# A two-layer transformer kernel on eight cores: one loop of layer 0 skewed by a tile, PSUM banks of the K/V loop separated, a third weight buffer

### Which function is being tuned?

```python
# layer 0
xn = layernorm(x)
s = causal_attention(xn)               # 32 query heads, 8 KV heads of 64
out = (xn @ W0) * scale                # W0 is 2048 x 2048
v_norm = maximum(norm(out), 1e-7)
out = out * (tanh(v_norm) / (v_norm + 1e-7))
o_norm = maximum(norm(out), 1e-7)
out = out * minimum(0.99 / o_norm, 1.0)
x = x + s * silu(out)
# layer 1
xn = layernorm(x)
q = relu(xn @ Wq) / sqrt(128); k = relu(xn @ Wk) / sqrt(128)   # 16 heads of 128
v = xn @ Wv; u = silu(xn @ Wu)
kv = k.T @ v                           # per head, over all tokens, no softmax
s = (srms_norm(q @ kv) * u) @ Wo
g = silu(moe(xn))                      # 8 experts of 1792, top 2, and a shared one
x = x + s * g
```

### What was edited?

Three things are changed. In `phase_p2` the chain of tile tt-1 is listed after the products and evictions of tile tt, and the last chain follows the loop. In the K/V loop K, V and the products `k.T @ v` get two banks each (0 and 1, 2 and 3, 4 and 5), where K and V had shared a bank. In the second loop of `phase_p4` there are three `wp` buffers, and a panel's buffer is its number modulo 3.

```diff
-        for tt in range(NT):
+        def p2_chain(tt):
             sl = tt % 2
...
-            (loads of s_ and x_, four mm_group, four evictions: moved, see below)
             em.op("scalar", "activation", o2[sl][:, :], o_[sl][:, :], AF.Square,
                   r=(Bo[sl],), w=(Bo2[sl],))
...
             em.dma("qsync", x1_scr[tt * 128:(tt + 1) * 128, :], x_[sl][:, :],
                    r=(Bx[sl],), w=(Bx1_scr,))
+
+        for tt in range(NT):
+            sl = tt % 2
+            em.dma("qsync", s_[sl][:, :], s_scr[tt * 128:(tt + 1) * 128, :],
+                   r=(Bs_scr,), w=(Bs[sl],))
+            em.dma("qsync", x_[sl][:, :], x_h[tt * 128:(tt + 1) * 128, :],
+                   w=(Bx[sl],))
+            for kc in range(4):
+                bank = (tt * 4 + kc) % 4
+                em.mm_group(
+                    pb[bank][0:128, 0:512],
...
+                    r=(Bxn, Bw0), w=(Bpb[bank],))
+                em.op("vector", "tensor_tensor",
+                      o_[sl][:, kc * 512:(kc + 1) * 512],
...
+            if tt > 0:
+                p2_chain(tt - 1)
+        p2_chain(NT - 1)
...
         def kv_op(pidx):
...
-            ob = 2 + pidx % 2
+            ob = 4 + pidx % 2
...
             em.mm_group(
-                pb[sl][0:128, 256:512],
+                pb[2 + sl][0:128, 0:256],
...
-                r=(Bxn, Bwv[wsl_]), w=(Bpb[sl],))
-            em.op("scalar", "copy", vt_[sl][:, :], pb[sl][0:128, 256:512],
-                  r=(Bpb[sl],), w=(Bvt[sl],))
+                r=(Bxn, Bwv[wsl_]), w=(Bpb[2 + sl],))
+            em.op("scalar", "copy", vt_[sl][:, :], pb[2 + sl][0:128, 0:256],
+                  r=(Bpb[2 + sl],), w=(Bvt[sl],))
...
-        for i in range(2):
+        for i in range(3):
             t_, b_ = arena.alloc("wp4", [128, DC * 512], BF16); wp.append(t_); Bwp.append(b_)
...
                 for np8 in range(8):
-                    sl = np8 % 2
+                    sl = np8 % 3
                     load_np(wp[sl], Bwp[sl], W_s, np8, 256)
...
             for np8 in range(4):
-                sl = np8 % 2
+                sl = np8 % 3
                 load_np(wp[sl], Bwp[sl], Wos, np8, 512)
```

More of the change, by code:

```diff
@@ L608, in phase_p2 @@
             cc = stp[:, 18:19]; mlt = stp[:, 19:20]
[L609 to L624, removed]
             em.op("scalar", "activation", o2[sl][:, :], o_[sl][:, :], AF.Square,
@@ L662, in phase_p2 @@
                    r=(Bx[sl],), w=(Bx1_scr,))
+        for tt in range(NT):
[8 more added lines that the diff above has]
+                    pb[bank][0:128, 0:512],
+                    [(xn_ft[:, dc * T + tt * 128:dc * T + (tt + 1) * 128],
+                      w0sb[:, dc * D + kc * 512:dc * D + kc * 512 + 512])
+                     for dc in range(DC)],
+                    r=(Bxn, Bw0), w=(Bpb[bank],))
+                em.op("vector", "tensor_tensor",
+                      o_[sl][:, kc * 512:(kc + 1) * 512],
+                      pb[bank][0:128, 0:512], scl[:, kc * 512:(kc + 1) * 512],
+                      ALU.mult, r=(Bpb[bank], Bscl), w=(Bo[sl],))
+            if tt > 0:
+                p2_chain(tt - 1)
+        p2_chain(NT - 1)
         arena.reset()
```

### What does the profiler show before the change?

One profiled execution on the slowest core, in us unless ns is written; L12 is line 12 of the kernel. 1 busy time (PEld: TensorE's weight loads), 2 busy tenths in 40 slices (PEclk: granted clock), 3 DMA queues, 4 the chain that ended last, 5 costly groups with the idle time before them and its releaser, 6 DMA issues.

```text
span 12010.5 us, 121217 instructions; the slowest of 8 cores (11919.9 to 12010.5 us)
## 1 busy us (share of the span) xinstructions
PE 9745.1 (81%) x44312; PEld 4289.8 (36%) x44312; DVE 2768.1 (23%) x4398; ACT 1860.3 (15%) x3211; POOL 356.9 (3%) x557
## 2 busy tenths in 40 slices
PE   3957778778846267777779999999999999999985
PEld 2514141141132156422224444444444444444432
DVE  4141413302204532111110012222222222222223
ACT  1121414414412200011110100000000000000000
POOL 0000000000001000000000000000000000000000
PEclk9757575585568689977779999999999999999998
DMA  2203030030032211244442325252525353535346
GB/s 66 40 14 61 3 61 12 3 70 2 2 75 109 109 32 29 51 84 83 82 83 50 89 44 127 56 127 60 126 61 119 67 115 71 113 71 113 70 100 167
DMA packets 318531, 845.42 MB, mean 70 GB/s; under 512 B 37880, under 2 KB 75000, under 8 KB 290688
## 3 DMA queue, kind: packets, MB, share of 16 engines
q0 software_dynamic: 79248, 395.38, 19.2%
q1 hardware_dynamic: 238704, 442.30, 12.6%
HBM read 1027.36 MB, written 201.33 MB: 102 GB/s over the span
## 4 chain that ended last, share of the span: by engine, by line
PE 68%; DMA 16%; DVE 9%; issue 3%; ACT 2%; POOL 1%; SPq 1%; DVEq 0%; ACTq 0%; POOLq 0%
PE pb L164 67%; DMA s_scr<-s0st 5%; DVE rnrow L164 4%; DMA y<-B_sb 3%; DMA acci<-acc_scr 2%; DMA s_scr<-s1st 2%; DVE ln_st L164 2%; DMA wp<-Wus 1%; DMA wp<-Wqs 1%; DMA w0sb<-w 1%; DVE p2st L164 1%; ACT stats2t L164 1%; POOL p2s L164 1%; PE pbT L164 1%; ACT p2o L164 1%
## 5 line engine op out<-in xcount | busy, mean ns | idle before, releaser
L164 PE MATMUL pb<-xn_ftt,w 128*128 128x512 bf16 x16128 | 3501.9, 380 | 0.5 <-DVE grows L164 0.5
L164 PEld LDWEIGHTS pb<-xn_ftt,w 128*128 128x128 bf16 x16128 | 1582.1, 98 | 1928.2 <-issue 38.5
L164 PE MATMUL pb<-w2sl,H_sb 128*128 128x512 bf16 x8064 | 1822.8, 389 | 226.8 <-DVE acco L164 215.0
L164 PEld LDWEIGHTS pb<-w2sl,H_sb 128*128 128x128 bf16 x8064 | 799.0, 100 | 1250.6 <-issue 358.0
L164 ACT ACTIVATE pt<-pb,cstt 128x512 bf16<-128x512 f32 x1280 | 805.2, 687 | 1482.7 <-PE pb L164 1480.1
L164 ACT ACTIVATE sl_sc<-a_sc 128x512 f32<-128x512 f32 x448 | 282.8, 631 | 4359.7 <-DVE a_sc L164 4359.7
L164 DVE TENSOR_TENSOR H_sb<-sl_sc,pb 128x512 bf16<-128x512 f32 x504 | 346.9, 688 | 1586.8 <-PE pb L164 1586.8
L164 PE MATMUL pb<-pt,v_aug 128*65 128x512 bf16 x1280 | 688.5, 629 | 15.4 <-ACT pt L164 6.7
L164 DVE SCALAR_TENSOR_TENSOR acco<-pb,gatest,acci 128x512 f32<-128x512 f32 x512 | 384.4, 751 | 1168.3 <-PE pb L164 631.2
L164 PE MATMUL pb<-q,k 64*128 64x512 bf16 x1280 | 644.0, 615 | 3.8 <-DVE q L164 3.8
L164 PE MATMUL pb<-rnrow,cstt 1*64 1x512 f32 x256 | 247.5, 1068 | 473.5 <-DVE rnrow L164 473.5
(11 more groups left out here) (113 smaller groups left out, 4490.6 us busy)
## 6 DMA issues: line engine op xcount, KB each, us to landing
acc_scr<-acco SPq DMA_DIRECT2D x512, 256.0 KB, 3.7
acci<-acc_scr SPq DMA_DIRECT2D x512, 256.0 KB, 5.1
w<-w1s POOLq DMA_DIRECT2D x126, 512.0 KB, 5.2
w<-w3s POOLq DMA_DIRECT2D x126, 512.0 KB, 5.2
w2sl<-w2s POOLq DMA_DIRECT2D x36, 1792.0 KB, 16.5
wsl<-wqTs POOLq DMA_DIRECT2D x64, 512.0 KB, 5.4
wosl<-woTs POOLq DMA_DIRECT2D x64, 512.0 KB, 5.5
wp<-Wqs POOLq DMA_DIRECT2D x32, 1024.0 KB, 9.0
```

The source lines that it names most:

```text
L164: inst = getattr(engobj, op.fn)(*op.args, **op.kwargs)
```

### How fast was the old version?

| | |
|---|---|
| time, two runs | 12527.74 and 12977.3 us, median 12752.52 us |
| the profiled execution, its own time | 12012.13 us |
| span of the profiled core (slowest of 8) | 12010.5 us |
| spans of the eight cores | 11919.9 to 12010.5 us |
| mean granted TensorE clock, by core | 0.837 to 0.843 |
| TensorE matmul busy, share of the span | 9745.1 us, 81% |
| VectorE busy | 2768.1 us, 23% |
| ScalarE busy | 1860.3 us, 15% |
| GpSimd busy | 356.9 us, 3% |

### Faster or slower?

The kernel with the change takes 12186.83 us (median of 11 runs, 11621.94 to 12802.44), the kernel before 12751.72 us (median of 10). So the kernel is 3.4% faster where 1.6% was forecast. The profiled execution went from 12010.5 to 11653.4 us on its slowest core, 357.1 us less.

A forecast was written before the change was run, and what follows sets the result against it. It took VectorE to bound layer 0's loop, TensorE the K/V loop, and saw TensorE waiting for weights in the panel loop. 19 + 145 + 58 - 21, about 200 us, gave 12550 us, range 12270 to 12740 us.

The forecast's parts named there:

- The K/V term: K/V loop: separate banks remove TensorE's 170.9 us of eviction waits, leaving 1 to 2 us at each of 16 gates; saving 145 us.
- "about half" of the waits between panels: Panel loop: the third buffer removes about half of TensorE's 65.1 and 41.0 us waits for Wq and Wu, 50 us.
- The loss at the chunk boundaries: Panel loop: Wo's panel 3 and the next chunk's panel 0 share buffer 0; 7 us lost at three boundaries, 21 us.
- Wo was forecast at 8 us: Panel loop, products with Wo: the third weight buffer removes perhaps 8 us of waiting.
- Layer 0's loop: `phase_p2`: VectorE's 2.11 us idle goes 16 times, 34 us; the later first chain gives back about 15; net 19 us.
- The opposite case: K/V loop and long feed-forwards: denser products are answered by a lower granted clock, the gain gone, at about 12800 us.
- The 0.79 of the second loop: Granted clock in the panel loop, against 0.92 in the K/V loop, taken to show that denser products get a lower clock.

### Why was the prediction wrong: right places, waits priced without the clock?

The forecast named the right stages and the right direction, but not the size: 200 us, 1.6%, where the ratio says 3.4%, the profiled executions lie 357 us apart and the changed stages 335. Of the 134 us that were missing in the stages, 62.5 are in the K/V loop, 41.2 in the stretches of Wq and Wu, 25.2 in the loops of Wo and the rest in layer 0. 12186.83 us also lies under the range (12270 to 12740), and there chance has a part: the medians, each over many executions of very different length, lie 565 us apart, more than the change was seen to bring. 357 us off 12751.72 us would have been 12395 us, inside the range.

**The main cause of the gain is the K/V loop of layer 1's attention.** K and V were written into the two halves of one PSUM bank, and the products with V waited for VectorE to evict K. With separate banks the loop took 490.5 us instead of 698.0 us, 207.5 of the profiled execution's 357 us; with this part of the change alone it took 488.0 us, and the loop behind it with Wq, Wu and Wo changed by 13 us only (1339.6 us for 1352.8). That TensorE had to wait is the kernel's own rule of tracking whole banks. The Trainium skill, page "PSUM — Partial Sum Buffer", section "PSUM bank collisions raise a hardware error", says that such a rule is needed, since two engines may not be in the same bank and quadrant (32 partitions) at once even at other columns; no run here lets them meet.

**The K/V term was mis-sized, 145 us forecast and 207.5 us measured, by a cost that the wait table doesn't hold.** The prediction read 170.9 us of waits and left 1 to 2 us at each of 16 gates. That part was right: waits fell from 177.1 to 22.1 us, with up to 1.7 us left at a gate. It put everything beyond the waits at nothing, and that step failed. But TensorE's busy time for the same products fell as well, from 522.16 to 469.91 us. Behind each of the 15 waits of about 6.6 us, where the router's gates held VectorE, the next 16 products took 3.57 us instead of 1.91 and the 16 with K 2.15 to 2.77 instead of 1.91: the granted clock had fallen to its lower level. With the gates' operations spread out and the banks still shared, no wait for the eviction was longer than 1.1 us, the clock of the loop went from 0.92 to 1.00, and busy time fell by 37 us beside 88.7 us of waiting. The remaining 15 to 18 us are overlap: a wait of 0.68 us cost about 0.16 us more than its length, since groups without a wait between them start 1.74 us apart and last 1.91. The Trainium skill, page "TensorE: Matmul & The Clock Gate", section "HAM oscillation — how this bites in real kernels", describes waits for a transfer that let the clock fall, so that each burst of products behind them starts slow. The trace agrees, with a wait for an eviction in the transfer's place: 3.57 us against 1.91.

**The third weight buffer: "about half" of the waits between panels was the other failed step.** Forecast were 50 us; the four stretches of Wq and Wu became 91.2 us shorter. The prediction gave no reason for the half. The queue wasn't limited by its bandwidth, it was limited by when a buffer came free: a load of some 9 us could start only when a panel's products had ended, and the other panel's products lasted 7.1 us. With three buffers the loads overlapped in part, landed in some 10 us, and in the first stretch the transfers went from 118 to 139 GB/s. The waits inside the stretches fell from 85.8 us (106.1 less the 20.3 ahead of the very first panel) to 12.0 us; the other 17 us are slower products behind some of the waits of 2 us and more (64 products in 16.86 and 15.36 us, against 13.97 at the full clock) and lost overlap. With the third buffer alone the stretches took 115.2 to 117.9 us against 138 to 140.

**The loss at the chunk boundaries was forecast rightly.** The last panel of Wo and the first of Wq share a buffer, the load can't be fetched ahead, and TensorE waits 11.05, 11.46 and 11.87 us there. Waits of 6.35, 3.91 and 4.47 us for the second panel went away: 19.7 us lost, 21 forecast. (These 14.7 us of waits lay inside the stretches and are part of the 91.2 us; without them the stretches gained 76.5 us.)

**Wo was forecast at 8 us, and gained about 47.** Its loops with the boundary waits are 12.2 us shorter; with the 34.4 us of new waits taken out they are 46.6 us shorter. In the trace TensorE's waits for ScalarE's staging buffers, which the stores empty, fell from 60.4 to 21.1 us. The third buffer alone brought this, 59.5 to 20.5 us on one core; the separate banks alone did not. Why the stores are in time is open. Perhaps they meet fewer weight loads, since three panels of Wo are now fetched during the loop over heads; that was not tried.

**Layer 0's loop: right.** 24.1 us measured, 19 forecast. With the chain listed a tile later VectorE no longer idles 2.11 us for ScalarE's Square. From the first GpSimd product to the last, 15 tiles on, it is 347.1 instead of 382.8 us, 35.7 us less where 34 were forecast, and the first chain, which starts 11.6 us later, takes the rest back where 15 were forecast.

**The opposite case didn't come.** It said that denser products would be answered with a lower clock. In the stages touched here the reverse was measured: fewer gaps, a higher clock (0.92 to 0.99 in the K/V loop), and the long feed-forwards behind stayed the same (5679.0 and 5682.3 us). It isn't excluded for a still denser kernel: with the gates spread out as well, in one execution, half the cores had a clock of 0.94 in the feed-forwards for 0.98. The 0.79 of the second loop, which the forecast took for a sign, comes from its loop over heads, with a clock of 0.53 at 70.47 us of products in 121 us; its stretch with Wq and Wu had 0.95.

### What carries over to other kernels?

The table of waits was a lower bound here of what they cost on TensorE (155.0 of 207.5 us). Compare the duration of the same group of matmuls ahead of a wait and behind it; if it is longer behind, add the difference, and compare the busy time too, which a pure saving of waits would leave alone. Where a small chain of another engine holds up an eviction only now and then, as the gates did here at every eighth pair, spreading its operations over the loop removes the long waits without any more memory. With two buffers a load must fit into the other buffer's work; if it doesn't, look at the gaps in the transfers before calling it bandwidth: a third buffer filled them here.

### What did the runs show of the hardware?

- The granted clock fell over a wait of 6.64 us: 16 products took 3.57 us instead of 1.91, the next 16 2.61, then 1.91 again. Over the waits of 0.68 to 1.7 us in the K/V loop it didn't fall. Behind waits of 2.2 to 3.5 us in the loop with Wq and Wu it went both ways: 64 products took 13.97 us behind 2.29 and 3.02 us, but 15.66 behind 2.21, 15.36 behind 3.23 and 16.86 behind 3.47.
- 126 waits of 0.69 us in the mean, with TensorE idle 15% of the K/V loop, still left its clock at 1.00. With 15 of them at 6.6 us it was 0.92, and the groups with V behind the other, short waits still took 1.91 us each.
- A wait of 0.68 us between groups of 16 products cost 0.84 us: the groups with V started 4.45 us apart for 3.61.
- Loads of 1 MB issued on one queue 6.9 us apart, two in flight for part of the time, landed in 10.4 and 10.6 us (medians); with two buffers in place of three they took 8.7 and 9.2 us.
